# Moving the residual reload and two SyncE transfers at the turn between batch rows

## The diff under test

At a turn, the second half of the placements for the next step no longer stands behind the completion of the first store of `mid`; the load of FFN tile 0 stands behind these placements and the second store. The reload of `resid` for the next row, with its wait for three stores, moves from the end of the turn to the middle of the next row's first step, behind that step's placements. The first three steps of the last row, a loop before, are written out.

```diff
@@ loops
-            with eng.Fori(0, G - 1) as g:
+            for g in range(G - 1):
                 one(Step(B - 1, g, True, False), Step(B - 1, g + 1, True, False))
@@ SyncE, one(s, following), after place(s.qkv(1), 1, 1)
+                if s.ffn and s.g == 0:
+                    for c in range(1, 4):
+                        sp.wait_ge(mid_out[c], 16 * s.b)
+                    settle(sp)
+                    resid_load(s.b)
                 if s.weights:
                     fw_start(2 * s.g + 1)
@@
                 if s.last:
                     mid_store(s, 0)
+                place(s.qkv(0), 0, 1)
+                if s.last:
+                    mid_store(s, 1)
                     sp.wait_ge(mid_out[0], 16 * (s.b + 1))
                     settle(sp)
                     ffn_load(s.b, 0, 0)
-                place(s.qkv(0), 0, 1)
-                if s.last:
-                    for c in (1, 2):
-                        mid_store(s, c)
+                    mid_store(s, 2)
@@
                 if s.last:
                     mid_store(s, 3)
-                    for c in range(1, 4):
-                        sp.wait_ge(mid_out[c], 16 * (s.b + 1))
-                    settle(sp)
-                    resid_load((s.b + 1) % B)
```

## What the kernel has to compute

```
q, k = rope(ln(x) @ W_in.T + b_in)          # v from the same product
att  = softmax(mask(q @ k.T / sqrt(64)))     # 16 heads, 1024 x 1024
x    = x + (att @ v) @ W_out.T + b_out       # this sum is "mid"
xq   = fp4(ln(x))
x    = x + fp4(silu(xq @ fp4(Wg).T) * (xq @ fp4(Wu).T)) @ fp4(Wd).T
```

## Baseline

| what | value |
|---|---|
| median of 3 runs | 3357.15 us |
| the profiled execution, its own time | 3359.43 us |
| its span in the profile | 3357.3 us |
| PE, DVE, ACT, POOL busy | 90%, 75%, 57%, 52% of the span |
| SyncE's queue (SPq) in the chain that ended last | 14% |
| PE waiting for a `w_in` transfer (L692) | 8.2 us in 6 waits |
| `xf<-mid` transfer, issue to landing, around a turn | 2.0 us median |

### Profiler output for the unedited kernel

One profiled execution on the slowest core, in us unless ns is written; L12 is line 12 of the kernel. 1 busy time (PEld: TensorE's weight loads), 2 busy tenths in 40 slices (PEclk: granted clock), 3 DMA queues, 4 the chain that ended last, 5 costly groups with the idle time before them and its releaser, 6 DMA issues.

```text
span 3357.3 us, 74259 instructions
## 1 busy us (share of the span) xinstructions
PE 3038.2 (90%) x21796; PEld 2491.1 (74%) x21796; DVE 2508.5 (75%) x5094; ACT 1927.8 (57%) x4735; POOL 1734.9 (52%) x1932
## 2 busy tenths in 40 slices
PE   4999899998999899998999989999899998999976
PEld 3777677877777777776777777777777877777765
DVE  5666778787777867778677777778767787777787
ACT  3666565655666555665665555665555655665531
POOL 4555555564555554555455464555555564555531
PEclk7999899999999999999999999999999999999987
DMA  7434443433333433333433334333343333433300
GB/s 256 107 104 110 112 110 95 103 105 99 104 91 92 127 95 99 97 94 103 120 97 87 99 97 116 100 91 100 99 109 93 104 104 103 107 94 89 83 2 13
DMA packets 218918, 336.53 MB, mean 100 GB/s; under 512 B 55552, under 2 KB 96512, under 8 KB 218496
## 3 DMA queue, kind: packets, MB, share of 16 engines
q1 hardware_dynamic: 218496, 331.58, 36.3%
HBM read 105.92 MB, written 24.12 MB: 39 GB/s over the span
## 4 chain that ended last, share of the span: by engine, by line
PE 44%; DVE 28%; SPq 14%; issue 8%; DMA 4%; ACT 2%; POOL 1%; DVEq 0%; ACTq 0%; POOLq 0%
PE ps L817 8%; PE ps L692 7%; PE ps L800 7%; PE ps L694 6%; PE ps L693 6%; DVE rot L1091 6%; DVE nmax L1125 5%; SPq L547 4%; SPq L546 4%; SPq L545 4%; PE ps L784 4%; PE ps L785 4%; DVE qtmp L1050 2%; DVE qtmp L1054 2%; DVE h L1054 1%
## 5 line engine op out<-in xcount | busy, mean ns | idle before, releaser
L1309 POOL TENSOR_SCALAR arena<-arena,rinv 128x128 f32<-128x128 f32 (+7 forms) x1024 | 798.3, 780 | 1428.9 <-DVE rinv L1133 1428.0
L949 ACT ACTIVATE arena<-ps,nmax 128x128 f32<-128x128 f32 (+7 forms) x1024 | 767.5, 750 | 683.9 <-DVE nmax L1125 676.2
L1125 DVE TENSOR_REDUCE nmax<-ps 128x1 f32<-128x128 f32 (+7 forms) x1024 | 762.8, 746 | 397.7 <-PE ps L787 380.3
L974 ACT COPY arena<-ps 128x512 f32<-128x512 f32 (+3 forms) x1536 | 694.8, 485 | 445.8 <-PE ps L800 305.7
L800 PE MATMUL ps<-identf,arena 128*128 128x128 f32 x4608 | 688.5, 277 | 10.8 <-ACT arena L974 7.1
L784 PE MATMUL ps<-kh,qs 128*128 128x384 f32 (+5 forms) x1536 | 559.5, 365 | 103.0 <-ACT arena L949 60.7
L817 PE MATMUL ps<-arena,v 128*64 128x256 f32 (+1 forms) x5120 | 556.2, 364 | 0.1
L785 PE MATMUL ps<-kl,qs 128*128 128x384 f32 (+5 forms) x1536 | 528.5, 345 | 0.0
L800 PEld LDWEIGHTS ps<-identf,arena 128*128 128x128 f32 x4608 | 501.9, 143 | 13.6 <-POOL arena L1309 8.1
L817 PEld LDWEIGHTS ps<-arena,v 128*64 128x64 f32 x5120 | 346.0, 137 | 188.9 <-issue 34.2
L784 PEld LDWEIGHTS ps<-kh,qs 128*128 128x128 f32 x1536 | 296.0, 193 | 151.5 <-issue 106.3
(11 more groups left out here) (324 smaller groups left out, 5931.4 us busy)
## 6 DMA issues: line engine op xcount, KB each, us to landing
qs<-rot SPq DMA_DIRECT2D x1024, 64.0 KB, 2.0
kh<-rot SPq DMA_DIRECT2D x1024, 64.0 KB, 2.0
kl<-rot SPq DMA_DIRECT2D x1024, 64.0 KB, 2.0
w_in<-win_split SPq DMA_DIRECT2D x63, 512.0 KB, 3.8
w_v<-wv_split SPq DMA_DIRECT2D x32, 512.0 KB, 3.5
w_out<-wout_split SPq DMA_DIRECT2D x32, 512.0 KB, 3.6
resid<-in_x SPq DMA_DIRECT2D x8, 1024.0 KB, 5.7
mid<-resid SPq DMA_DIRECT2D x28, 256.0 KB, 3.4
```

The costliest lines, as they stand in the source:

```text
L949: act.activation(prob(u, 0, w).rearrange("p (c k) -> p c k", k=chunk), src, ACT.Exp, bias=nmax[:, u % STATS:u % STATS + 1], scale=1.0, acc ...
L974: act.copy(pt_dst(u, j0, nj), ps[:, 4 + tg % 2, 0:nj * P].rearrange("p (j q) -> p j q", q=P)).then_inc(pt_ok, 1)
L1125: dve.tensor_reduce(nmax[:, u % STATS:u % STATS + 1], ps[:, b0:b0 + w // chunk, 0:chunk], axis=AX.XY, op=ALU.max, negate=True).then_inc(ma ...
L1309: pool.tensor_scalar(pr, pr, rinv[:, u % STATS:u % STATS + 1], 1.0, ALU.mult, ALU.mult).then_inc(prob_ok, 1)
```

## A guess before measuring

It took SyncE's queue as the chain at a turn. About +20 us from VectorE's stops, -1 to +2 us for the written-out row and -3 us coming back at turns gave 3374 us, range 3355 to 3393.

## Measured

The edit cost 1.3% of the run time.

| | before | after |
|---|---|---|
| median | 3356.82 us (4 runs, 3351.70 to 3362.36) | 3401.69 us (4 runs, 3395.24 to 3404.57) |
| profiled execution, its own time | 3359.43 us | 3404.57 us |
| its span | 3357.3 us | 3402.8 us |
| VectorE waiting for `xf<-mid` | none in the list of waits | 44.0 us in 7 waits |
| TensorE waiting for `w_in` (matmuls) | 8.2 us in 6 waits | 1.9 us, in one wait |

The ratio of after to before is 1.0133, with a 95% interval of 1.0117 to 1.015: slower by 39 to 50 us.

What follows compares the result with a forecast made beforehand.

Steps and rivals of the forecast that it cites:

- The wait, "about 6 us" at each of 7 turns: At turns, VectorE stops about 6 us at its read of FFN tile 0, landing at 2441 against a read at 2434.93.
- Slack takes a part: I count 3 us net for each of 7 turns: After VectorE's stop at turns, slack absorbs part of about 6 us, leaving 3 us net each, about +20 us.
- the prediction's case for the other side: Pipeline absorbs the whole 6 us by step end; 1 us per turn and 3 more return: 3347 us; faster had 0.12.
- At most 1 us: TensorE waits about 2 us a turn for late transfers; at most 1 us of that can come back.
- the period of 97.4 us at the entry to the last row: Product of the turn to that of the next step, 97.4 us; ordinary steps 96 to 97, so little cost there.
- The late transfers after it then wait for nobody: Once VectorE and TensorE stop at a turn, the late transfers behind that stop hold up no engine; no size given.
- The written-out row, "-1 to +2 us": Writing out the last row changes little, as its looped steps show nearly no idle time at the jump: -1 to +2 us.

## Review

### Why the prediction was wrong

The prediction said 3374 us, range 3355 to 3393 us, slower; measured were 3401.69 us, 44.9 us slower than the kernel before. The direction and the mechanism were right. The forecast of +17 us was less than half of what came, because of one term: it let slack take up half of each wait.

**Main cause.** At each turn between batch rows the load of FFN tile 0 is issued behind 24 placements and a second store and lands too late. VectorE, which works in program order, stops at the `bn_stats` that reads it, 44.0 us in 7 waits. With only this order changed the kernel took 3413.61 us where the kernel before took 3352.87 us. With only this order put back, and the rest of the change kept, it took 3338.96 us.

**The wait, "about 6 us" at each of 7 turns: right.** The sum from the issue times gave a landing at 2441 us against a read at 2434.93 us. The changed kernel waited 6.5 to 7.4 us at six turns and 2.6 us at the first, where SyncE has no FFN store to wait for ahead of the placements. The sum for 7 turns would have been 42 us, and the trace has 44.0 us; that they are so close is in part luck, six terms too small and one too large. The 2.0 us to landing that the sum used is the median of these transfers here. The Trainium skill (DMA: Bandwidth & Descriptors, "Anatomy of one DMA — SWDGE (gpsimd) path") has a fixed cost of about 2.0 us for transfers that GpSimd issues, most of it until the last byte is confirmed. The transfers here are issued by SyncE; their 2.0 us from issue to landing are close to that figure, and no run here shows what they consist of.

**"Slack takes a part: I count 3 us net for each of 7 turns": this step failed.** Nothing was taken up. Across the six turns the distance from one `bn_stats` of tile 0 to the next grew by 43.2 us in sum, 7.2 us each, for waits of 6.9 us on average. A kernel with the load behind 18 placements instead of 24 had only 19.4 us of such waits and was 24 us slower (16 to 32 us); in its trace the steps across and behind the turns grew by 20.0 us. So waits of 3 us pass about whole, too. With this falls the prediction's case for the other side, in which the pipeline takes up all of the 6 us and the kernel ends at 3347 us. The reason can be read from the order of work. Right behind the stopped instruction stand a maximum of the softmax, a rotation and the last subtraction of the other tile's `hqT`, and TensorE stopped for 8.08 us for the last of these. A stall of one engine is taken up only if the others have work in store. TensorE had none: before the change it already waited 0.59 us for this same subtraction at this turn, so a delay of VectorE was at once one of TensorE.

**"At most 1 us" per turn from the late transfers: mis-sized.** The prediction took the period of 97.4 us at the entry to the last row as that of a turn's following step, and saw in it nearly no cost. It was the cheap one. Measured from `bn_stats` to `bn_stats` it took 96.2 us, and the five behind a jump back of the outer loop took 99.7 to 104.7 us. With the load early and the reload of `resid` moved, TensorE's waits for late transfers at the turns vanished and the kernel gained 10 to 21 us, about 2 us per turn. In the steps behind the turns it shows as 687.2 us instead of 702.9 us.

**"The late transfers after it then wait for nobody": right, so the other part of the change brought little.** Before, TensorE waited 13 us for late transfers at five turns. With only the load's order changed 0.7 us of that was left, and in the whole change none: the stop itself lets the transfers catch up, and the moved reload had nothing left to take. But the steps behind the turns took 706.0 us in the changed kernel, no less than the 702.9 us before, since something else became late there. From `bn_stats` to the first placement of the next batch it was 23.6 us before (2434.93 to 2458.48), 20.6 us with the load early and the rest of the change kept (2422.01 to 2442.62), and 22.8 us in the changed kernel (2471.43 to 2494.22). In the first SyncE waited 4.3 us for the last store of `mid`; in the last it waited 6.4 us for the rotated q and k, which come from VectorE and GpSimd and were late themselves, as VectorE reached its first maximum behind the loop's jump 15.95 us after `bn_stats` instead of 12.85 us.

In the times the two parts about add up: the order of the load alone +56 us by its ratio, the rest alone -16 us, together +40 us, and +45 us measured. The traces don't show that the gain of 16 us survives beside the stop. The steps across and behind the turns took 1399.4 us in the changed kernel and 1400.0 us with the order alone changed (1353.1 us before); most of the 9 us between these two executions, 7.5 us, lies in the ordinary steps, which the change doesn't touch. A second execution of the changed kernel had 1394.4 us. So 0 to 6 us of the gain may survive there, and it can't be said more closely.

**The written-out row, "-1 to +2 us": not contradicted.** Alone it took 3350.99 us against 3352.87 us, ratio 0.9983 to 1.001, 6 us faster to 3 us slower.

**What stays open.** The order of the load alone costs 56 us (46 to 67 us) where VectorE's waits are 47.0 us. Its profiled execution was 54.5 us longer than that of the kernel before: 50.1 us up to the first `bn_stats` of tile 0 and in the steps across and behind the turns, and the other 4.4 us in ordinary steps and at the end, where nothing waits for this load. A share of the clock is possible in the 50.1 us. After 8 us of idleness TensorE ran its next 18 matmuls at a granted clock of 0.50, 1.7 us longer per turn than before, but the kernel before had a stretch at 0.57 behind the loop's jump that the changed one hadn't at that place. In sum TensorE was busy for 1227.5 to 1231.6 us in the steps across and behind the turns in three kernels with the load early, and for 1235.3 to 1246.0 us in four executions with it late. Idle matmuls in the wait raised the clock in the down product from 0.50 to 0.67, and the kernel took 3405.01 us beside 3403.41 us without them. So the clock's share is not shown, and the intervals allow that there is none.

### What to carry to other kernels

Before a transfer is moved behind a batch, take two times: when the first reader gets to it, and when it will land by the issue times of all that now stands ahead. If the second is later, count the difference in full wherever the reader is an engine that works in order and another engine waits for what stands right behind it; slack has to be shown by a row. If a row says that the second engine already waits for that instruction, there is none. And where a loop's steps differ, read the period of each kind, the ones inside the loop first, before one of them is called typical.

### What the runs showed of the hardware

- The jump back of the outer loop, whose body is four steps written out, is not small: SyncE stood for 4.94 us without any wait shown, from 2453.35 to 2458.29 us, in the chain of the kernel before. TensorE and VectorE showed 2.21 and 2.82 us of "issue" at that turn, and such stretches of 2.2 and 2.7 to 3.3 us stand at the five turns at which the loop jumps back and at neither of the other two. In the changed kernel they were 0.4 to 0.7 us on TensorE and 4.0 to 4.4 us on VectorE. In the short loop of the last row VectorE's was 0.22 us.
- Keeping TensorE busy in a wait did not keep the clock for the work behind it: the granted clock was 1.00 during 90 idle matmuls and in the 2.8 us of near idleness behind them, and 0.67 in the next 4.2 us, the down product (0.59 to 0.70 at the six turns).
